# Every engine's step in a software-pipelined transformer tower put into another order

### Which function is being tuned?

```
h = item_emb + 0.1 * mask * layernorm(gelu(cat(gelu(item W), gelu(geo W), gelu(visit W)) @ w_fuse + b))
h = h + attention(layernorm(h))            # 4 heads of 16, softmax over 128 keys
x = layernorm(h);  w = x @ wr + br         # one weight per token
y = gelu_tanh(x @ w1 + b1) @ w2 + b2       # 64 -> 256 -> 64
out = h + x + (y * w at the top 63 tokens of each sequence by w, else 0)
```

### What does the change do?

The arithmetic stays. VectorE does its third norm's residual and statistics one step earlier in its program (for e and not d), and scores' maxima 0, 2 and 3 and c2 at the end of the step before; `moments` is split into `means` and `variances`, and those of the second and third norm alternate. ScalarE's exponentials are written at the start of the next step in the order 2, 3, 0, 1, x2t is copied before fused is evacuated, and x3t before q; a one-element Gelu_apprx_tanh stands between. TensorE transposes x3 before the maxima, computes the transposed scores before v, and the projection before the second feed-forward product. GpSimd copies the visit features before xw.

```diff
 # GpSimd
+                if on(nxt):
+                    visit(nxt, 1 - odd, half + 1 + odd)
                 if on(d):
...
                 if on(nxt):
-                    visit(nxt, 1 - odd, half + 1 + odd)
                     base(nxt, 1 - odd)
 # ScalarE, step
+                if on(e):
+                    exponentials(e, 2)
+                if on(e):
+                    exponentials(e, 3)
+                if on(e):
+                    exponentials(e, 0)
+                if on(e):
+                    exponentials(e, 1)
...
+                if on(b):
+                    wait(act, "xt_ready", 1, b)
+                    ends(act, "v_ready", 1, b - 1)
+                    act.activation(x2t[:, :], bank[4][:, 0:2 * P], ACT.Copy).then_inc(S["x2t_ready"], 1)
                 if on(a):
                     wait(act, "fu_ready", 1, a)
                     ends(act, "ft_ready", 1, a - 1)
                     act.activation(fused[:, :], bank[6][:, 0:2 * P], ACT.Gelu, bias=w["b_fu"]
                                    ).then_inc(S["fused_ready"], 1)
...
                 if on(d):
                     wait(act, "x3t_ready", 1, d)
                     act.activation(x3t[:, :], bank[ffn_bank(d) + 1][:, 0:2 * P], ACT.Copy
                                    ).then_inc(S["x3t_out"], 1)
+                if on(d) and not late(i):
+                    act.activation(table_for[0:1, 0:1], ident[0:1, 0:1], ACT.Gelu_apprx_tanh)
+                if on(b):
+
+                    wait(act, "q_ready", 2, b)
+                    ends(act, "st_ready", HEADS, b - 2)
+                    act.activation(by_row(q_s[1 - odd][:, :]), two_banks(Q_BANKS),
+                                   ACT.Identity, bias=w["b_q"]).then_inc(S["qs_ready"], 1)
                 if on(d):
-                    ends(act, "f2_ready", 1, d - 1)
...
+                    hidden(d, 0)
+                if on(d):
+                    hidden(d, 1)
 # VectorE
+            def residual(d):
+
+                wait(dve, "wo_ready", 1, d)
+                dve.tensor_tensor(of(R, d), of(R, d),
+                                  wo_bank(d)[:, 0:GB * D].rearrange("p (b d) -> p b d", b=GB),
+                                  ALU.add).then_inc(S["h2_ready"], 1)
+
...
+                if on(d):
+                    center(c3, of(R, d), mv3, "c3_ready", d)
...
                 if on(d):
                     wait(dve, "rs3_ready", 1, d)
                     ends(dve, "r_ready", 1, d - 1)
                     ends(dve, "x3t_ready", 1, d - 1)
                     wait(dve, "c3_ready", 1, d)
                     scale(x3, c3, rs3, "x3_ready")
...
+                if on(c):
+                    maxima(c, (1,))
...
+                if on(e) and not late(i + 1):
+                    residual(e)
+                if on(a):
                     wait(dve, "s1_ready", 1, a)
                     dve.tensor_tensor(of(R, a), s1[:, :, :], u[:, :, :], ALU.add
                                       ).then_inc(S["h1_ready"], 1)
...
+                if on(e) and not late(i + 1):
+                    wait(dve, "h2_ready", 1, e, alone=True)
+                    stats(kept(e), st3, "st3_ready", e)
...
+                if on(a):
+                    wait(dve, "h1_ready", 1, a, alone=True)
+                    stats(kept(a), st2, "st2_ready", a)
+                if on(e):
+                    means(st3, mv3, "st3_ready", "mv3_ready", e)
+                if on(a):
+                    means(st2, mv2, "st2_ready", "mv2_ready", a)
                 if on(d) and not late(i):
                     ffn_out(d)
+                if on(a):
+                    variances(mv2, ve2, "mv2_ready", "ve2_ready", a)
+                if on(e):
+                    variances(mv3, ve3, "mv3_ready", "ve3_ready", e)
+                if on(b):
+                    maxima(b, (0,))
...
+                if on(b):
+                    maxima(b, (2,))
+                if on(a):
+                    center(c2, of(R, a), mv2, "c2_ready", a)
+                if on(b):
+                    maxima(b, (3,))
+                if on(d):
+                    wait(dve, "xw_ready", 1, d)
+                    dve.tensor_reduce(of(W, d), xw[:, :, :], AX, ALU.add
+                                      ).then_inc(S["w_ready"], 1)
 # TensorE
-                    ends(pe, "hid_ready", 2, e - 1)
+                    wait(pe, "hid_ready", 2, e - 1)
...
-                if on(b):
-                    wait(pe, "qs_ready", 1, b)
-                    for j in range(2):
-                        last = mm(bank[4][:, j * P:(j + 1) * P], x2t[:, j * P:(j + 1) * P],
-                                  w["w_v"], start=True, stop=True)
-                    last.then_inc(S["v_ready"], 1)
                 if on(c):
                     wait(pe, "max_row_in", 16, c)
...
+                if on(b):
+                    wait(pe, "qs_ready", 1, b)
+                    for j in range(2):
+                        last = mm(bank[4][:, j * P:(j + 1) * P], x2t[:, j * P:(j + 1) * P],
+                                  w["w_v"], start=True, stop=True)
+                    last.then_inc(S["v_ready"], 1)
...
+                if on(e) and not late(i):
+                    project(e)
                 if on(d) and not late(i):
                     ffn_second(d)
-                if on(e) and not late(i):
-                    project(e)
```

More of the change, by code:

```diff
@@ L144, in build @@
         hid = sb("hid", [P, 2, GT])
+        table_for = sb("table_for", [1, 1])
         wt_rank = sb("wt_rank", [P, P])
@@ L373, in step @@
                                        ).then_inc(S["xw_ready"], 1)
+                if on(d):
+                    wait(pool, "x3_ready", 1, d, alone=True)
                     pool.tensor_tensor(of(R, d), of(R, d), x3[:, :, :], ALU.add
@@ L407, in _, with exponentials, hidden @@
             act.wait_ge(zeros_ready, 3)
+            def exponentials(c, h):
+                ends(act, "pv_ready", 1, c - 1)
+                wait(act, "st_ready", HEADS, c, h + 1)
+                act.activation(prob[:, :, h, :], bank[h].rearrange("p (b q) -> p b q", b=GB),
+                               ACT.Exp, scale=SCALE).then_inc(S["prob_ready"], 1)
+            def hidden(d, m):
+                ends(act, "f2_ready", 1, d - 1)
+                wait(act, "f1_ready", 4, d)
+                act.activation(by_row(hid[:, m, :]), two_banks((ffn_bank(d), ffn_bank(d) + 1), m),
+                               ACT.Gelu_apprx_tanh, bias=w["b_1"][:, m:m + 1]
+                               ).then_inc(S["hid_ready"], 1)
             def step(i, odd, half):
                 a, b, c, e, d = i + 2, i + 1, i, i - 1, i - 2
+                if on(e):
[6 more added lines that the diff above has]
+                    exponentials(e, 1)
                 if on(a):
@@ L431, in step @@
                                    ).then_inc(S["fused_ready"], 1)
-                if on(b):
-                    wait(act, "xt_ready", 1, b)
-                    ends(act, "v_ready", 1, b - 1)
-                    act.activation(x2t[:, :], bank[4][:, 0:2 * P], ACT.Copy).then_inc(S["x2t_ready"], 1)
                 if on(c):
@@ L440, in step @@
                                    ).then_inc(S["max_t_ready"], 1)
-                if on(b):
-                    wait(act, "q_ready", 2, b)
-                    ends(act, "st_ready", HEADS, b - 2)
-                    act.activation(by_row(q_s[1 - odd][:, :]), two_banks(Q_BANKS),
-                                   ACT.Identity, bias=w["b_q"]).then_inc(S["qs_ready"], 1)
                 if late(i):
@@ L452, in step @@
                                    ).then_inc(S["x3t_out"], 1)
-                if on(d):
-                    ends(act, "f2_ready", 1, d - 1)
[L455 to L466, removed]
+                if on(d) and not late(i):
[5 more added lines that the diff above has]
+                                   ACT.Identity, bias=w["b_q"]).then_inc(S["qs_ready"], 1)
+                if on(d):
+                    hidden(d, 0)
+                if on(d):
+                    hidden(d, 1)
             pipeline(act, step)
@@ L508, in stats, with means @@
                 last.then_inc(S[done], 1)
-            def moments(st, mv, ve, st_done, mv_done, ve_done, g):
+            def means(st, mv, st_done, mv_done, g):
                 wait(dve, st_done, 1, g, alone=True)
@@ L515, in moments, with variances @@
                 last.then_inc(S[mv_done], 1)
+            def variances(mv, ve, mv_done, ve_done, g):
                 wait(dve, mv_done, 1, g)
@@ L522, in over_features, with center @@
                 return column.unsqueeze(2).to_broadcast([P, GB, D])
-            def center(dst, src, mv, done):
+            def center(dst, src, mv, done, g):
+                wait(dve, "mv" + done[1:], 1, g)
                 dve.tensor_tensor(dst[:, :, :], src, over_features(mv[:, :, 0]), ALU.subtract
@@ L614, in maxima @@
                                       AX, ALU.max, negate=True).then_inc(S["max_ready"], 1)
```

(87 more changed lines are left out.)

### Where does the old version spend its time?

The page is one execution under the profiler, slowest core; times in us unless marked ns, Lnnn a source line. Parts: engine busy times, 40 slices in busy tenths (PEclk is TensorE's granted clock), DMA queues, the critical chain, the costliest instruction groups (busy, mean ns, idle before and its releaser), DMA issues.

```text
span 578.1 us, 16134 instructions
## 1 busy us (share of the span) xinstructions
PE 476.1 (82%) x5636; PEld 370.7 (64%) x5636; DVE 438.8 (76%) x1657; ACT 374.7 (65%) x630; POOL 345.4 (60%) x410
## 2 busy tenths in 40 slices
PE   0677688999898989889889889898988899977853
PEld 0455466777676767767667767676776677756643
DVE  1366667787887878787878788787877888786887
ACT  0425557767777777767676777777777677754540
POOL 5476356666665667666656756566766667341465
PEclk9979889998999999999999999989999999896555
DMA  3112011111011111111111102111111111000244
GB/s 99 22 27 30 14 24 23 23 22 19 11 22 17 22 22 22 22 22 22 22 22 16 21 12 21 18 22 22 22 22 22 22 22 21 3 2 3 61 116 115
DMA packets 23716, 15.80 MB, mean 27 GB/s; under 512 B 18832, under 2 KB 21520, under 8 KB 23568
## 3 DMA queue, kind: packets, MB, share of 16 engines
q0 software_dynamic: 6144, 9.97, 13.1%
q1 hardware_dynamic: 17552, 5.58, 3.6%
HBM read 11.08 MB, written 4.19 MB: 26 GB/s over the span
## 4 chain that ended last, share of the span: by engine, by line
PE 37%; issue 21%; DVE 20%; ACT 10%; POOL 5%; another core or an unknown queue 4%; DVEq 1%; DMA 0%; ACTq 0%; SPq 0%; POOLq 0%
PE psum L951 6%; ACT prob L464 5%; PE psum L863 5%; PE psum L871 3%; DVE st L507 3%; PE psum L808 3%; ACT L464 3%; PE psum L915 3%; DVE neg_max L612 3%; PE psum L892 2%; POOL rs L313 2%; DVE mv L514 2%; PE psum L920 2%; PE psum L890 2%
## 5 line engine op out<-in xcount | busy, mean ns | idle before, releaser
L313 POOL TENSOR_TENSOR rs<-ve,minus_half 128x4 f32<-128x4 f32 x96 | 101.2, 1054 | 143.4 <-DVE ve L517 139.3
L305 POOL DMA_INDIRECT G<-table,idx x128 | 125.5, 980 | 40.4 <-issue 36.6
L612 DVE TENSOR_REDUCE neg_max<-psum 128x4 f32<-128x512 f32 x128 | 84.3, 682 | 7.1 <-PE psum L863 7.1
L784 PE MATMUL psum<-wt,hid 128*128 128x64 f32 x512 | 69.1, 291 | 11.9 <-ACT hid L457 11.3
L784 PEld LDWEIGHTS psum<-wt,hid 128*128 128x128 f32 x512 | 64.6, 205 | 16.9 <-ACT hid L457 14.1
L464 ACT ACTIVATE prob<-psum 128x512 f32<-128x512 f32 x128 | 66.1, 602 | 2.3 <-PE psum L826 2.0
L457 ACT ACTIVATE hid<-psum,wt 128x512 f32<-128x512 f32 x64 | 40.5, 684 | 29.1 <-PE psum L951 29.0
L863 PE MATMUL psum<-k_s,q_s 32*128 32x128 f32 x1024 | 42.9, 311 | 12.3 <-ACT prob L464 12.2
L826 PE MATMUL psum<-q_s,k_s 32*128 32x128 f32 x1024 | 40.7, 291 | 12.1 <-issue 10.5
L507 DVE BATCH_NORM_STATS2 st<-psum 128x6 f32<-128x64 f32 x128 | 20.0, 219 | 40.1 <-PE psum L941 23.2
L863 PEld LDWEIGHTS psum<-k_s,q_s 32*128 32x128 f32 x1024 | 36.5, 211 | 19.8 <-issue 11.8
(11 more groups left out here) (112 smaller groups left out, 1085.7 us busy)
## 6 DMA issues: line engine op xcount, KB each, us to landing
out<-R SPq DMA_DIRECT2D x11, 256.0 KB, 2.9
G<-table,idx POOLq DMA_INDIRECT x128
wt<-packed SPq DMA_DIRECT2D x1, 1028.0 KB, 5.0
out<-R SPq DMA_DIRECT2D x2, 512.0 KB, 4.1
q_s<-max_t SPq DMA_DIRECT2D x32, 8.0 KB
out<-R SPq DMA_DIRECT2D x2, 128.0 KB, 2.6
ids_sb<-ids SPq DMA_DIRECT2D x1, 64.0 KB, 2.0
```

Of the source, the lines that this page charges most:

```text
L305: pool.indirect_dma_start(G[par][:, b, :], None, table, bass.IndirectOffsetOnAxis(ap=idx[par][:, b:b + 1], axis=0),).then_inc(gathered[par ...
L313: pool.tensor_tensor(rs[:, :], ve[:, :], minus_half[:, :], ALU.pow).then_inc(S[dst], 1)
L612: dve.tensor_reduce(neg_max[:, GB * h:GB * h + GB], bank[h].rearrange("p (b k) -> p b k", b=GB), AX, ALU.max, negate=True).then_inc(S["max ...
L784: last = mm(bank[ffn_bank(d) + 1][:, s * D:(s + 1) * D], hid[:, m, slot(s)[0]], w["w_2"][:, m * D:(m + 1) * D], start=(m == 0), stop=(m == 1))
```

### How long did it take before?

| | before |
|---|---|
| time, median of 3 | 577.8 us (574.65 to 581.62) |
| the profiled execution | 580.23 us, span 578.1 us |
| TensorE busy | 476.1 us, 82% |
| VectorE busy | 438.8 us, 76% |
| ScalarE busy | 374.7 us, 65% |
| GpSimd busy | 345.4 us, 60% |
| table loads on ScalarE | 93, of 1283 ns each |
| mean granted clock of TensorE | 0.931 |

### Faster or slower?

Run time went up by 0.94%.

| | before | after |
|---|---|---|
| time, median of 13 | 577.8 us (573.72 to 589.15) | 583.36 us (578.65 to 589.3) |
| ratio to before | | 1.0094, 95% interval 1.0056 to 1.0133 |
| the profiled execution | 580.23 us, span 578.1 us | 587.15 us, span 585.3 us |
| mean granted clock of TensorE | 0.931 | 0.896 |

The new order is 0.9% slower, by 5.6 us. Forecast were 565 us and 551 to 581. These lines are from the page of the kernel after: busy time by engine, then two of the strips in 40 slices, then three of the costliest groups (busy, mean ns of one, idle time ahead of them and who ended it).

A forecast was written before the change was run, and what follows sets the result against it. Two chains were taken to share the bound of a 15.83 us step. Gains of 1.7 less 0.8, about 0.9 us per two steps, times 14 to 15, gave 13 us: 565 us, 551 to 581 in 8 of 10 cases.

The forecast's parts named there:

- VectorE's and ScalarE's chains share the bound: Loop step of four rows, 15.83 us: VectorE's run of operations and the feed-forward, hidden, exponentials and scores chain both bound it.
- VectorE's stretch "without a hole": VectorE from the fused features' statistics to the last maximum, 11.9 us without idling, then 2.65 us more before the next statistics.
- VectorE's nameless wait of 2.3 us in every second step: At the fused features' statistics; to fall elsewhere, partly under the new wait for the projection, taken as 1.0 us.
- The third norm's transposed output copied ahead of q: Copy of x3t before q's evacuation, claimed to gain 0.4 us per two steps.
- The second norm's transposed output copied before fused: Copy of x2t ahead of fused, claimed to gain about 0.3 us.
- TensorE's wait for h2: h2 comes before h1, so TensorE's 1.01 us wait goes; matters only in the step that VectorE bounds already.
- VectorE's chain grows by 0.4 us a step: Strongest way to slower: two added operations, 0.4 us a step net, nameless wait fully exposed, 589 us; over 1% slower: 0.17.
- The early table load wins little by itself: Table load ahead of hidden: little gain, as hidden now waits for matmuls and not for the table.

### Why was the prediction wrong?

**The main cause.** The reordering was to save 0.9 us in every two steps of the loop, 13 us in all. At full clock it saved nothing: a step takes 15.69 us against 15.68 in the profiled executions. What makes it slower (5.6 us in the medians, 7.2 us between the profiled executions) is TensorE's granted clock, which falls to half more often: between 90 and 510 us it was at half for 51 us where the old order had 10. A step with a fall and the next one take 33.0 us for 31.4. The 27 steps from the fourth copy of the maxima to the thirty-first last 436.9 us (87.7 to 524.6 us); 27 steps at full clock would be 423.6, so eight falls, seven of 6.8 us and one of 10.2, cost 13.3 us. In the old order these steps last 423.6 us (93.5 to 517.1 us). Set against the 13.3 us are 5.8 us by which the filling of the pipeline ahead of them got shorter, and 0.3 us at the end: 7.2 us, and the spans differ by 585.3 - 578.1 = 7.2 us. The mean clock bears this out beyond one trace: it was 0.896 to 0.922 in all 19 executions of the new order and 0.919 to 0.940 in the 20 of the old one measured on two other occasions.

**Why there is no gain at full clock, and what the falls come with: where the gathers lie.** In each step GpSimd fetches the next group's embeddings by four gathers (indirect DMAs by row number), and TensorE's products are signalled late while such a row of gathers is issued. The recorded ends don't show it; the engines that wait for the products do. In the old order the last gather is issued 0.4 us ahead of the first feed-forward products or 0.5 us behind them, and hidden (the activation behind these products) starts 1.9 or 2.5 us behind their start. In the new order it is issued 1.1 us behind it, and hidden starts 3.0 to 3.5 us behind. In the steps right behind a fall the gathers lie earlier against the products, and hidden starts 2.1 to 2.8 us behind. Where the second gather was late by itself it was 1.21 us.

The new order put the copy of the row numbers, which lets the gathers start, behind the maxima 0, 2 and 3. In the old order GpSimd had its norm operation to end at 312.5 first, and started the gathers at 312.63. In the new order GpSimd is ready at 310.6, the row numbers are copied at 311.68, and the first gather starts at 312.96, after a wait of 2.3 us:

```profile
308.63 2.01 POOL L314 TENSOR_TENSOR rs<-ve,minus_half 128x4 f32<-128x4 f32 x2 [0.21 <-DVE ve L541]
...
311.68 0.16 DVE L653 COPY idx<-idx_all 128x4 int32 x1
...
312.96 1.07 POOL L306 DMA_INDIRECT G<-table,idx  x1 [2.32 <-issue]
```

That this place matters was shown with the copy of 0.16 us put some 3 us earlier in VectorE's program and nothing else: 568.1 us against 582.3 us for the new order on the same chip. The wait ahead of hidden went from 55.5 to 22.8 us, a step at full clock from 15.7 to 14.98 us, and between 90 and 510 us the clock was at half for 7 us in place of 38. Most of these 14 us are the shorter step; the rarer falls are worth 2 to 3 us.

**The steps of the prediction, one by one.**

- *VectorE's and ScalarE's chains share the bound, about 15.8 us a step.* The step time was right for the pairs that were read; over ten steps it is 15.68 us. VectorE's stretch "without a hole" had two small ones, 0.36 us ahead of the norm's scale and 0.24 us ahead of statistics, which change nothing in the sum.
- *VectorE's nameless wait of 2.3 us in every second step, at the fused features' statistics, falls elsewhere and hides partly under the wait for the projection, 1.0 us gained per two steps.* This is the step that failed, and it was the largest term of the sum. The wait was not VectorE's own. It was TensorE, held up at the transposes of the fused features: the statistics start 2.3 us behind the transposes' recorded end and 2.3 us behind the start of the last gather. In the new order the wait at the statistics is down to some 0.4 us or less in most steps, but the hold-up meets hidden in every step at full clock, by 1.8 to 2.3 us over the 1.21 us that it needs. Nothing hides it there: the projection now waits for hidden too, and starts right behind it.
- *The third norm's transposed output copied ahead of q, 0.4 us per two steps.* It happened: after the copy of the maxima the first feed-forward products start 1.5 us later, before it was 1.9 or 2.4 us. None of it arrived. Hidden starts 4.5 to 5.0 us after that copy, before it was about 4.35 us. A product started earlier inside the hold-up is signalled no earlier.
- *The second norm's transposed output copied before fused, about 0.3 us.* At 313 us this copy starts 0.42 us behind the start of its transposes, before 0.57 us: half of what was put down for it, and none of it is left in the step.
- *TensorE's wait for h2 (the residual behind the attention block) ahead of the embedding product goes.* It went, 1.01 us in every second step, and brought nothing, as was said for the step that VectorE bounds.
- *VectorE's chain grows by 0.4 us a step.* A step at full clock is no longer for it. VectorE is 20.9 us less busy and now waits for v and for the scores.
- *The early table load wins little by itself.* Hidden waits for its products and not for the table in both orders. With the early load alone taken out the kernel took 592.2 us, so it does no harm.
- *The clock.* The prediction took 1.00 from a row of 92 us in mid-loop, and put no term for falls into the sum; they cost 13.3 us in the profiled execution. In the new order they come behind the hold-up. In two executions of it every fall between 90 and 510 us, 13 in all, began in a step in which hidden came 3.4 to 3.5 us behind its products, and none in a step with 3.0. In one such step hidden waits 2.36 us and starts at 270.26, and the clock is at 0.50 from 272.90 to 279.70.

```profile
270.26 1.26 ACT L423 ACTIVATE hid<-psum,wt 128x512 f32<-128x512 f32 x2 [2.36 <-remote]
...
279.83 0.69 ACT L446 ACTIVATE cat<-psum,wt 128x512 f32<-128x512 f32 x1 [2.18 <-PE psum L915]
```

The second row shows the price: `cat`, the embedding's activation, waits 2.18 us for its product, and in steps at full clock about 0.4. The Trainium skill (TensorE: Matmul & The Clock Gate, What's actually happening) says that the clock is either full or half and that activity decides. Every stretch of a fall here is at 0.50, so the trace agrees on the two levels.

**What stays open.** That the falls belong to the hold-up is made likely by the run that shortened it (7 us at half clock in place of 38), but not shown: that edit changed the step as a whole. With TensorE's product for v put back ahead of the scores, or without the early table load, the hold-up was about the same, the clock was at half for 68 and 65 us, and falls began in steps with 3.0 us as well. One product more in each step, behind the hold-up, left 31 us at half and 588.2 us. So the number of falls also moves with small shifts of the order, which no run here explains.

Nor is the clock all that moves the time. Single executions of the old order took 568.91 us with a mean clock of 0.929 and 588.17 us with 0.920, and in one of the old order with a product added a step at full clock took 15.2 us. That the old order's 15.68 us and the new one's 15.69 us are the same is read from one execution of each.

It was not tried what about the gathers holds TensorE: GpSimd's making of descriptors, the transfer itself, or the supply of TensorE's instructions. The time of the last gather alone does not decide it: in three steps of the new order in which the first gather stood 0.6 to 1.8 us further ahead of the other three, hidden started 1.2 to 2.1 us behind its products, though the last gather was issued 1.1 to 1.8 us behind them. The earlier copy also brought the gathered rows sooner. TensorE waits for them in neither kernel between 90 and 510 us, but GpSimd waited 26.0 us for them in the new order and 14.5 us with the early copy, and what part of the 14 us comes from this was not separated. The Trainium skill (Runtime: NRT & Kernel Launch, Instruction fetch mechanics) says that a sequencer fetches its next instructions through a DMA queue of its own; no run here shows whether such fetches stand behind the gathers.

### What carries over to other kernels?

When a wait in the profile has no name, find who is late before you give a part of it away: compare the start of the waiting engine with the start of the product it waits for, in several steps, and look at what else moves with the difference. In a reordered pipeline follow the small operations that release transfers; the place of an index copy of 0.16 us was worth 14 us. And read the granted clock of the loop as a quantity of its own, since an order with equal steps at full clock can still lose by falling out of it.

### What did the hardware show unexpectedly?

- TensorE's products were signalled up to 2.3 us later than needed when a row of gathers by GpSimd (128 rows each, about 1 us to issue) lay beside them. When the gathers moved ahead, most of the hold-up at the hidden activation went (22.8 us in place of 55.5), and the wait ahead of the copy of the values' products grew from 26.5 to 49.4 us.
- A fall of the clock of 6.8 us in a step lengthened it from 15.7 to 18.5 us; the step behind it took 14.5 us and gave 1.2 us back. In that step the hidden activation started 2.10 us behind its products in place of some 3.0.
- The median of the same kernel before differed little between chips (577.8, 581.6 and 580.85 us), but its single runs lay between 568.91 and 589.15 us. Three profiled executions with the same full-clock steps (the new order twice, and once without its early table load) differed in their time at half clock, and their spans with it: spans of 578.9, 585.3 and 593.4 us with mean clocks from 90 to 510 us of 0.96, 0.94 and 0.92.
